# Attention and mixture of experts: loops written out, projection halves placed anew, shared chunks first, and routing weights repeated over partitions by DMA

**Profile.** The page is one execution under the profiler, slowest core; times in us unless marked ns, Lnnn a source line. Parts: engine busy times, 40 slices in busy tenths (PEclk is TensorE's granted clock), DMA queues, the critical chain, the costliest instruction groups (busy, mean ns, idle before and its releaser), DMA issues. The chain is left out here.

```text
span 3894.5 us, 84445 instructions
## 1 busy us (share of the span) xinstructions
PE 3651.9 (94%) x27930; PEld 1609.4 (41%) x27930; DVE 2790.5 (72%) x7613; ACT 2544.2 (65%) x2967; POOL 940.4 (24%) x1568
## 2 busy tenths in 40 slices
PE   2799999999999999999999669999999999999998
PEld 1233323232233233333332136565565565655655
DVE  8678778777787788778873266666666666666666
ACT  0799989899999999999999533333333333333332
POOL 4232333233333323332331121111111111111110
PEclk7899999999999999999999879999999999999999
DMA  3333333333333332333331121111111111111110
GB/s 80 68 69 69 69 80 80 70 69 80 80 69 69 80 80 61 75 80 73 66 77 34 57 58 41 41 44 44 44 43 44 44 44 44 42 36 42 44 44 17
DMA packets 581457, 228.48 MB, mean 59 GB/s; under 512 B 479824, under 2 KB 580832, under 8 KB 581088
## 3 DMA queue, kind: packets, MB, share of 16 engines
q1 hardware_dynamic: 574000, 221.05, 24.9%
q10 hardware_dynamic: 7088, 3.02, 0.3%
HBM read 73.03 MB, written 33.55 MB: 27 GB/s over the span
## 5 line engine op out<-in xcount | busy, mean ns | idle before, releaser
L414 ACT ACTIVATE prob<-psS 128x1024 f32<-128x1024 f32 x2048 | 1952.5, 1024 | 233.5 <-PE psS L709 222.7
L721 PE MATMUL psO<-prob,v_stat 128*32 128x512 f32 x8192 | 1095.0, 607 | 3.6 <-ACT prob L414 2.0
L709 PE MATMUL psS<-qk 64*128 64x512 f16 x4096 | 780.0, 386 | 99.7 <-ACT prob L414 37.7
L1070 ACT ACTIVATE sig<-psG,unscale 128x512 f32<-128x512 f32 x384 | 263.9, 687 | 880.1 <-PE psG L1367 841.0
L709 PEld LDWEIGHTS psS<-qk 64*128 64x128 f16 x4096 | 197.1, 93 | 1127.9 <-ACT prob L414 1054.4
L1147 DVE TENSOR_TENSOR hid<-hid 128x512 f16<-128x512 f32 x384 | 269.2, 701 | 461.2 <-ACT hid L1049 406.8
L1367 PE MATMUL psG<-xT,w_f 128*128 128x512 f16 x2304 | 561.5, 380 | 18.5 <-DVE w_f L1141 18.5
L1387 PE MATMUL psD<-w_f,hid 128*128 128x256 f16 x4608 | 565.6, 273 | 0.2 <-DVE hid L1147 0.2
L1367 PE MATMUL psU<-xT,w_f 128*128 128x512 f16 x2304 | 561.2, 380 | 0.0
L1387 PEld LDWEIGHTS psD<-w_f,hid 128*128 128x128 f16 x4608 | 450.8, 98 | 132.3 <-DVE hid L1147 0.7
L1015 POOL TENSOR_SCALAR x_parts_f<-x_scaled 128x1024 f16<-128x1024 f32 x32 | 89.6, 2800 | 1243.9 <-DMA x_scaled<-x 1236.8
(11 more groups left out here) (198 smaller groups left out, 3434.4 us busy)
## 6 DMA issues: line engine op xcount, KB each, us to landing
x_tile<-in_L_attn_x SPq DMA_DIRECT2D x64, 256.0 KB, 3.3
y<-in_L_attn_x SPq DMA_DIRECT2D x16, 1024.0 KB, 6.8
x<-y SPq DMA_DIRECT2D x16, 1024.0 KB, 4.3
x_scaled<-x SPq DMA_DIRECT2D x32, 512.0 KB, 4.3
xb<-x SPq DMA_DIRECT2D x32, 512.0 KB, 3.9
out<-yb SPq DMA_DIRECT2D x32, 512.0 KB, 3.2
qk<-parts SPq DMA_TRANSPOSE x128, 4.6
xT<-x_parts SPq DMA_TRANSPOSE x64, 3.8
```

Source lines behind the costliest of these rows:

```text
L414: nc.scalar.activation(prob[:, n % 8, :], psS[:, n % 2, :], ACT.Exp, scale=DH ** -0.5 / (QS * QS)).then_inc(exp_done, 1)
L709: mm = pe.matmul(psS[:, n % 2, 512 * e:512 * e + 512], qk[r, par, 1, pair, P * s:P * s + P], qk[r, par, 0, pair, 512 * h:512 * h + 512], s ...
L721: mm = pe.matmul(psO[32 * j:32 * j + 32, h, :], vstat[:, s, j].rearrange("p a d -> p (a d)"), prob[:, (4 * s + 2 * h + j // 2) % 8, 512 * ...
L1070: nc.scalar.activation(sig[:, c % 2, :], psG[:, c % 2, :], ACT.Silu, scale=unscale[:, 0:1]).then_inc(sig_done, 1)
```

**Old kernel.**

- median of 3 runs: 3893.7 us (3888.67 to 3894.98)
- the profiled execution: 3896.17 us, span 3894.5 us
- TensorE busy (matmul): 3651.9 us (94%)
- VectorE busy: 2790.5 us (72%)
- ScalarE busy: 2544.2 us (65%)
- GpSimd busy: 940.4 us (24%)
- mean granted TensorE clock: 0.977

**Reference program.**

```python
def quat_linear(x, W, b):                      # 256 -> 256, four 64-wide components
    A = einsum('btcd,wdo->btcwo', x.reshape(B, T, 4, 64), W) + b
    ...                                        # signed sums of A give r, i, j, k
# attention, x is [16, 1024, 256], 16 heads of 16
q, k = quat_norm(quat_linear(x, qW, qb)), quat_norm(quat_linear(x, kW, kb))
v = quat_linear(x, vW, vb)
scores = einsum('bthd,bshd->bhts', q, k) * 16 ** -0.5 + mean(sin(J)) * 0.1
x = layernorm(x + quat_linear(einsum('bhts,bshd->bthd', softmax(scores), v), oW, ob))
# feed forward on S = 16384 tokens, C = 256
shared = (silu(x @ shared_gate_w.T) * (x @ shared_up_w.T)) @ shared_down_w.T     # 512 hidden
s = sigmoid(x @ router_w.T)                    # 16 experts in 4 groups
sb = s + correction_bias                       # the best 2 groups by their top 2, then the top 4 in them
combine[token, expert] = s[chosen] / sum(s[chosen])
h = silu(einsum('sc,ech->esh', x, gate_w)) * einsum('sc,ech->esh', x, up_w)      # 64 hidden per expert
routed = einsum('esh,ehc->sc', h * combine.T[:, :, None], down_w)
out = layernorm(x + shared + routed)
```

**Patch.** The hardware loops over batches and tiles are replaced by Python loops, so each engine's program is written out. In attention the two halves of a q/k or v projection stand two slots apart, and for the second tile of a group VectorE computes the inverse norms after the addition of the output projection. In the feed forward the four shared chunks come first and the eight routed ones after them. The matmul with `pick` is gone. The f32 weights are transposed by TensorE, stored by SyncE to a buffer in HBM as 16 rows, and read back by four DMAs per tile, issued by GpSimd, that repeat each row over 64 partitions of `spread`; VectorE multiplies with that. The weights of the routed and shared chunks change places in the same way, and x for the split is loaded two tiles ahead.

```diff
@@ -204,13 +204,8 @@
                     body(b * 4 + hg, hg, b, par, edge)
                 batch_end(b, par)
             prologue()
-            batch(0, 0, "first")
-            with eng.Fori(0, (B - 4) // 2) as b2:
-                for odd in range(2):
-                    batch(b2 * 2 + 1 + odd, 1 - odd, "")
-            batch(B - 3, 1, "")
-            batch(B - 2, 0, "last but one")
-            batch(B - 1, 1, "last")
+            for b in range(B):
+                batch(b, b % 2, {0: "first", B - 2: "last but one", B - 1: "last"}.get(b, ""))
...
@@ -228,8 +223,8 @@
         NOG = len(OGROUPS)
 
 
-        PIECES = {0: "qk a", 1: "qk a", 3: "out 0", 4: "out 0", 6: "qk b", 7: "qk b", 9: "out 1", 10: "out 1", 12: "v", 13: "v"}
-        PART = {0: 0, 1: 1, 3: 0, 4: 1, 6: 0, 7: 1, 9: 0, 10: 1, 12: 0, 13: 1}
+        PIECES = {0: "qk a", 2: "qk a", 3: "out 0", 4: "out 0", 6: "qk b", 8: "qk b", 9: "out 1", 10: "out 1", 12: "v", 14: "v"}
+        PART = {0: 0, 2: 1, 3: 0, 4: 1, 6: 0, 8: 1, 9: 0, 10: 1, 12: 0, 14: 1}
...
@@ -631,12 +626,15 @@
                     if prep:
                         take_qk(u, k, hg % 2)
                         squares(u)
-                        inverse_norms(u)
+                        if k == 0:
+                            inverse_norms(u)
                     if two:
                         if hg == 2 and k == 0:
                             dve.wait_ge(y_biased, b * ST + ST)
                         add_proj(n, po, two[k])
                     if prep:
+                        if k:
+                            inverse_norms(u)
                         normalise(u, k, 16 * (g + 4))
                         low_parts(u, k)
                     if k == 0:
...
+        spread = sb("spread", [P, 2, CR, TB])
...
         x16 = sb("x_parts_f", [P, 2, 2, SUB, P], F16)
-        cT = sb("cT", [P, 2, TB], BF16)
+        cT = sb("cT", [E, TB])
...
-        comb = sb("comb", [P, SUB, P], BF16)
+        comb_rows = nc.dram_tensor("comb_rows", [2, E, TB], F32, kind="Internal")
...
         def tiles(eng, prologue, main, tail):
 
             prologue()
-            main(0, 0, "first")
-            with eng.Fori(0, (NTB - 2) // 2) as h:
-                for odd in range(2):
-                    main(h * 2 + 1 + odd, 1 - odd, "")
-            main(NTB - 1, 1, "last")
+            for i in range(NTB):
+                main(i, i % 2, {0: "first", NTB - 1: "last"}.get(i, ""))
...
         @block.sync
         def _(sp):
@@ -937,7 +931,9 @@
                 sp.dma_start(xb[:, k], rows(x1, i)).then_inc(x_loaded[k], 16)
 
             def load_s(i):
-                if not (isinstance(i, int) and i == 0):
+                if i >= NTB:
+                    return
+                if i:
                     PL_X.wait(sp, i - 1, "lo")
                 sp.dma_start(xs[:], rows(x1, i)).then_inc(xs_loaded, 16)
...
-                sp.dma_start(wd[:, 0:CR, :], dw.rearrange("(c e) h o -> (e h) c o", e=2)).then_inc(loads[2], 16)
+                sp.dma_start(wd[:, CS:CH, :], dw.rearrange("(c e) h o -> (e h) c o", e=2)).then_inc(loads[2], 16)
                 sp.sem_inc(stored, 16)
                 turn(0, 0, "first")
+                load_s(1)
+                store_comb(0, 0)
+
+            def store_comb(i, k):
+                DV_F.wait(sp, i, "cT")
+                sp.dma_start(comb_rows[k], cT[:]).then_inc(comb_stored, 16)
 
             def store(i):
                 DV_L.wait(sp, i, f"n{SUB - 1}")
...
             def main(i, k, edge):
                 if edge != "last":
-                    load_s(i + 1)
                     turn(i + 1, 1 - k, edge)
+                    load_s(i + 2)
                     if edge != "first":
                         DV_L.wait(sp, i - 1, "y")
                     load(i + 1, 1 - k)
                 if edge != "first":
                     store(i - 1)
+                if edge != "last":
+                    store_comb(i + 1, 1 - k)
 
...
-            link(nc.gpsimd.memset(pick[:], 0.0))
-            for part in range(3):
-                v = pick[:].rearrange("p c (e h) -> p c e h", e=2)
-                link(nc.gpsimd.affine_select(out=v, in_=v, compare_op=ALU.not_equal, fill=1.0, base=-E * part,
-                                             pattern=[[-2, CR], [-1, 2], [0, EH]], channel_multiplier=1))
-            link(nc.gpsimd.memset(comb[:], 0.0))
...
+            split(1)
             pool.wait_ge(dve_setup, MAXIMA)
             nc.gpsimd.partition_all_reduce(wall[:], wmax[:], P, bass.bass_isa.ReduceOp.max).then_inc(wmax_all, 1)
 
+            def spread_comb(i, k):
+                pool.wait_ge(comb_stored, 16 * i + 16)
+                if i > 1:
+                    DV_C.wait(pool, i - 2, f"h{CH - 1}")
+                for early in range(2):
+                    cs = slice(CR // 2 * early, CR // 2 * early + CR // 2)
+                    for e in range(2):
+                        rows_of = comb_rows[k].rearrange("(c e) t -> e c t", e=2)[e][cs]
+                        nc.gpsimd.dma_start(spread[EH * e:EH * e + EH, k, cs],
+                                            rows_of.unsqueeze(0).to_broadcast([EH, CR // 2, TB])).then_inc(comb_spread[k][early], 16)
+
             def main(i, k, edge):
+                if i + 2 < NTB:
+                    split(i + 2)
                 if edge != "last":
-                    split(i + 1)
-            tiles(pool, lambda: None, main, lambda: None)
+                    spread_comb(i + 1, 1 - k)
+            tiles(pool, lambda: spread_comb(0, 0), main, lambda: None)
...
             def combine(i, k):
-                c1, c2, c3 = (comb[:, :, E * n:E * n + E] for n in range(3))
                 tt(i, "comb", w[:], w[:], wsum[:].unsqueeze(2).to_broadcast([P, SUB, E]), ALU.mult, "rec")
-                DV_F.wait(dve, i, "comb")
-                step(DV_F, V.tensor_copy(c1, w[:]))
-                tt(i, "r1", w[:], w[:], c1, ALU.subtract, "c1")
-                DV_F.wait(dve, i, "r1")
-                step(DV_F, V.tensor_copy(c2, w[:]))
-                tt(i, "r2", w[:], w[:], c2, ALU.subtract, "c2")
-                DV_F.wait(dve, i, "r2")
-                step(DV_F, V.tensor_copy(c3, w[:]))
 
             def copy_comb(i, k):
                 PE_F.wait(dve, i, "comb")
-                step(DV_F, V.tensor_copy(cT[:, k, :], psFh[:, 0:TB]))
+                if i:
+                    dve.wait_ge(comb_stored, 16 * i)
+                step(DV_F, V.tensor_copy(cT[:], psF[0:E, 0:TB]))
 
...
-                if c < CR:
-                    PE_C.wait(dve, i, f"comb{c}")
+                if c >= CS:
+                    if c in (CS, CS + CR // 2):
+                        dve.wait_ge(comb_spread[k][c > CS], i // 2 * 32 + 32)
                     DV_C.wait(dve, i, f"u{c}")
-                    step(DV_C, V.tensor_tensor(hid[:, c % 2], hid[:, c % 2], psC[:], ALU.mult))
+                    step(DV_C, V.tensor_tensor(hid[:, c % 2], hid[:, c % 2], spread[:, k, c - CS], ALU.mult))
...
             def front_comb(i, k):
-                DV_F.wait(pe, i, "c3")
+                DV_F.wait(pe, i, "comb")
                 for s in range(SUB):
-                    mm = pe.transpose(psFh[:, P * s:P * s + P], comb[:, s, :], idb[:])
+                    mm = pe.transpose(psF[0:E, P * s:P * s + P], w[:, s, :], id32[:])
                 step(PE_F, mm)
...
-                if c == 0:
-                    DV_F.wait(pe, i, "cT")
-                if c < CR:
-                    if c:
-                        DV_C.wait(pe, i, f"h{c - 1}")
-                    elif edge != "first":
-                        DV_C.wait(pe, i - 1, f"h{CR - 1}")
-                    step(PE_C, pe.matmul(psC[:], pick[:, c, :], cT[:, k, :], start=True, stop=True))
```

More of the change, by code:

```diff
@@ L847, in feed_forward @@
         id32 = sb("id32b", [P, P])
-        idb = sb("idb", [P, P], BF16)
         lower = sb("lower", [P, 4, 4])
-        pick = sb("pick", [P, CR, P], BF16)
+        spread = sb("spread", [P, 2, CR, TB])
         xb = sb("xb", [P, 2, SUB, D])
@@ L882, in feed_forward @@
         psC, psF = ps("psC", [P, TB]), ps("psF", [P, TB])
-        psFh = psF[:].bitcast(BF16)
         loads = [sem(n) for n in ("gate_loaded", "up_loaded", "down_loaded")]
@@ L900, in feed_forward @@
                   *[f"taken{s}" for s in range(SUB)], "esel", "w", "ws", "wr", "rec",
-                  "comb", "c1", "r1", "c2", "r2", "c3", "cT"]
+                  "comb", "cT"]
         DV_F = Steps(sem("dve_front"), RSTEPS)
-        PE_C = Steps(sem("pe_chunk"), [f"{n}{c}" for c in range(CH) for n in ("gate", "up", "comb")[:3 if c < CR else 2]])
+        comb_stored, comb_spread = sem("comb_stored"), [[sem(f"comb_spread{k}{h}") for h in range(2)] for k in range(2)]
+        PE_C = Steps(sem("pe_chunk"), [f"{n}{c}" for c in range(CH) for n in ("gate", "up")])
         down_done = sem("down_done")
@@ L906, in feed_forward @@
         high_done, low_done = sem("high_done"), sem("low_done")
```

(19 more changed lines are left out.)

**Forecast.** The prediction took TensorE to bound the feed forward and ScalarE's exponentials to bound attention. From 3894 us it took 42 us for the feed forward and 8 us for attention, giving 3844 us, range 3795 to 3890 us.

**Effect.** New time over old: 0.9771, so faster.

| | before | after |
|---|---|---|
| median of 3 runs | 3893.7 us | 3803.78 us (3802.62 to 3803.89) |
| ratio | | 0.9771, 95% interval 0.9749 to 0.9793 |
| span of the profiled execution | 3894.5 us | 3802.2 us |
| span's start to the first matmul of the feed forward's setup | 2238.5 us | 2189.7 us |
| that matmul to the first gate matmul | 44.5 us | 50.2 us |

A forecast was written before the change was run, and what follows sets the result against it.

The forecast's parts named there:

- late q and k: Attention, batch start: late transposed q and k cause ScalarE's 3.16 us wait; later second half and postponed norms may add about 20 us.
- Loops written out change nothing in a stream without gaps: Feed forward: writing out loops, like loading x earlier, was to change nothing in TensorE's gapless stream; no saving counted.
- the attention term: Attention: about 20 us saved if the loop's jump causes the batch-start wait, as much lost otherwise; counted as minus 8 us.
- The small gaps stay: Attention: ScalarE's small gaps were expected to stay, since setting halves apart does not make a filler shorter.
- The feared way to the other side: Feed forward: repeating DMAs land over 3 us late in each of 31 tiles, costing over 93 us, ending near 3945 us.

**Why the prediction was right, and where it was not.**

The kernel fell from 3893.7 to 3803.8 us, by 89.9 us; the forecast was 3844 us, in a range of 3795 to 3890 us. Two causes, each measured alone, make up 86.6 us of it: the hardware loops written out, 46.4 us, nearly all of it in attention, and the feed forward's shorter stream on TensorE, 40.2 us. The second was forecast with its mechanism. The first was forecast too small: with the 20 us that the forecast held possible there at best, its sum would have been 3832 us. That 3803.8 us still lies in the range is owed to the range's width.

- **The main cause of the larger part: the hardware loop over attention's batches.** With nothing but the loops written out the kernel took 3845.8 us against 3892.2 us, 46.4 us less, and attention's last exponential ended at 2150.1 us, where the whole change had 2149.6 us. The forecast allowed this stage 8 us, by weighing a saving of about 20 us, if a jump caused the 3 us gap at one batch start, against an equal loss if late q and k did. That term was mis-sized. The gap was the jump. At each of five back edges (the jumps from the loop's end to its start) TensorE waited about 3 us for nothing that the profile shows and ScalarE lost about 5 us with what followed, 24 us in all. The rest, about 20 us, was not thought of: inside the loop ten exponentials took 9.58 us, written out 9.48 us, on the engine that bounds the stage.
- **How the two are told apart.** With the loop written out for ScalarE alone the kernel lost 18.0 us and ran at 9.48 us with TensorE's five waits still there. With it written out for TensorE alone it lost 15.5 us, the five waits went, and a gap of 2.3 to 2.5 us stayed at each back edge, in which ScalarE had its scores and did not start. Both engines jump at the same time, so taking away one jump leaves the other's price.
- The Trainium skill, "Runtime: NRT & Kernel Launch", section "Instruction fetch mechanics", says that fetching ahead is sequential and that a taken branch to code outside the window at hand holds the engine until the code is fetched. The trace agrees as far as it goes: TensorE's branch took 3.8 to 4.5 us at each back edge of attention and 0.2 us in the feed forward, whose loop has 1326 records of TensorE in place of 4902; that code was fetched in that time is not shown. "Advanced Engine Details and Errata" of the same Trainium skill, section "Control Flow Timing", gives a compare-and-branch, the instruction that ends this loop, about 108 ns; TensorE's median of 3.8 us in attention is some 35 times that.
- **"Loops written out change nothing in a stream without gaps" held in the feed forward.** With the loops alone it took 1610.3 us against 1611.6 us. TensorE, which bounds that stage, jumps there in 0.2 us. VectorE goes on only about 4 us after its branch there, but it is busy for 917 of 1350 us and has the time. The step that failed was the attention term: it knew one price of the loop, the gap at a jump, priced it at 20 us at most, and set even that against a loss by the moved halves and norms, which together changed the time by less than 6 us.
- **The feed forward: right, and nearly to size.** Forecast was a net 42 us, from 54 us of broadcast matmuls taken out and 12 us lost to f32 transposes. The changed feed forward behind the old attention gave 40.2 us. By the traces the stage itself gave 49.3 us, as a tile fell from 50.0 to 48.5 us: eight broadcasts of 0.21 us go and the transposes cost 0.43 us in place of 0.22 us, a loss of 0.2 us a tile where 0.4 us was estimated. That 42 and 40.2 us lie so close is partly luck: the stage gave some 7 us more than forecast, and the setup before it took 5.7 us back. The order of the chunks and the earlier load of x were not tried by themselves.
- **The setup between the stages was forecast a few us shorter and came out 5.7 us longer.** The constants that GpSimd no longer prepares were not what the stage waited for. The second tile's split now stands in front of GpSimd's all-reduce of the maxima, which starts 6.1 us after it. This is read from the traces; no run moved the split back.
- **"The small gaps stay" was wrong, and it changed nothing.** Small gaps are ScalarE's waits of up to 0.6 us for scores. A slot (one of the places between scores where TensorE does other work) with half a projection takes TensorE about 2.19 us by the starts of its matmuls, more than the 1.91 us of two exponentials; with a lighter slot behind it TensorE catches up, and the small gaps fell from 89 to 41 us. But the gain was given back. In the second group of each batch TensorE now waits about 2 us for GpSimd's copy of v, 30.7 us in 16 waits, and attention ended no earlier than with the loops alone. Under the old loops the slots alone made the kernel 30.4 us slower, and with the norms moved as well 5.9 us faster, 0.9987 (0.9975 to 0.9999).
- **The feared way to the other side did not come.** The repeating DMAs take 10.4 us to land, not the 4 us assumed from other rows, but they are issued about 17.5 us before VectorE wants the first of them.

**What to carry to other kernels.**

Where an engine bounds a stage with a long row of short instructions, look in the trace for two prices of a hardware loop: a gap at regular distances for which the profile names no cause, and a pace that differs between the iterations inside the loop and those outside it. The recorded length of the branch tells the first from a cheap jump: 3.8 us in one loop of this kernel, 0.2 us in the other, on the same engine. All three can be read before anything is built, and writing the loop out for one engine at a time shows whose they are. When work is moved between slots, follow each buffer to its next user: here the new slots made two new waits, the moved norms took one of them away, and together the moves only broke even.

**What was not expected of the hardware.**

- Five jumps cost ScalarE about 4.8 us each (24.2 us in all), and more than one engine has its own: with TensorE's gone, ScalarE's still left a gap of 2.3 to 2.5 us.
- The same kind of jump took TensorE 3.8 us at the median in attention's loop and 0.2 us in the feed forward's.
- With on average one more instruction per exponential in the loop (1549 by the page, for 1536 exponentials) ten exponentials take 0.10 us longer. That the one causes the other is inferred.
- In the setup an all-reduce over partitions on GpSimd began 5.9 to 6.1 us after a split by the same engine (5.88 us in the kernel before, 6.00 and 6.10 us in the kernel with the feed forward changed alone), and 0.1 us after its input where no split came between.
